# Graph attention on one core: nine transposed row tiles on TensorE in two parts, projected rows copied by ScalarE and added by GpSimd

### Which function is being tuned?

```python
# x (8, 2048, 128), adj (8, 2048, 2048), W (128, 128), a1, a2 (128, 1), bias (2048, 128), all float32
h = jnp.einsum('bnf,fo->bno', x, W)
f1 = h @ a1
f2 = h @ a2
e = f1 + jnp.swapaxes(f2, 1, 2)
e = jnp.where(e >= 0, e, 0.2 * e)
attention = jax.nn.softmax(adj * e, axis=1)
return jnp.einsum('bij,bjo->bio', attention, h) + bias[None, :, :] + x
```

### What was edited?

TensorE transposes nine row tiles, in two parts of four and five tiles; the second part spans two PSUM banks. VectorE transposes seven tiles as squares and multiplies in three parts (512, 640 and 896 columns). at_ps still has three banks. The projected chunks are no longer added by VectorE in the loop: ScalarE copies each from side_ps into the columns of yT_sb that its matmuls had read, one step after the matmuls, and GpSimd adds it to out_sb (steps 6 to 9). The second half of the dot products moves to steps 9 to 12, the second sum to step 13, and x + bias to steps 12 to 15. Between two parts of transposes TensorE now has two chunks' matmuls. The last batch's additions stay on VectorE.

```diff
--- before.py
+++ after.py
@@ -45,21 +45,26 @@
     TOTAL = B * BLOCKS
     ALL_UNITS = B * UNITS
 
-    PE_TILES = 10
+
+    PART_TILES = [4, 5, 7]
+    PE_PARTS = len(PART_TILES) - 1
+    PE_TILES = sum(PART_TILES[:PE_PARTS])
     PE_ROWS = PE_TILES * P
     PER_CHUNK = CHUNK // P
-    PE_CHUNKS = -(-PE_TILES // PER_CHUNK)
+    AT_BANKS = CHUNKS - 1
+    PART_BANK = [0, 1]
     SQ_ROWS = N - PE_ROWS
     SQUARES = SQ_ROWS // SQ
     SQ_LOADS = QUADS * SQUARES // SQ_LOAD
-    PARTS = PE_CHUNKS + 1
+    PARTS = PE_PARTS + 1
 
 
     O_STEPS = [3, 4, 5, 6]
-    RESIDUAL_STEPS = [step + 2 for step in O_STEPS]
-    DOT_STEPS = [2, 3, 4, 5, 6, 7, 8, 9]
-    SUM_STEPS = [6, 10]
-    ADD_STEPS = [10, 11, 12, 13]
+    TAKE_O_STEPS = [step + 1 for step in O_STEPS]
+    ADD_O_STEPS = [6, 7, 8, 9]
+    DOT_STEPS = [2, 3, 4, 5, 9, 10, 11, 12]
+    SUM_STEPS = [6, 13]
+    ADD_STEPS = [12, 13, 14, 15]
     FOLDED = F // 4
 
     adj_by_tile = adj.rearrange("b (t p) (s c) -> b s p t c", p=P, c=CHUNK)
@@ -104,7 +109,7 @@
         a12 = sb("a12", [P, 2])
 
         yT_ps = psum("yT_ps", [P, CHUNKS, CHUNK])
-        at_ps = psum("at_ps", [P, PE_CHUNKS, CHUNK])
+        at_ps = psum("at_ps", [P, AT_BANKS, CHUNK])
         side_ps = psum("side_ps", [P, CHUNK])
 
         weights_landed = sem("weights_landed")
@@ -139,12 +144,13 @@
         f1_stored = sem("f1_stored")
         f1_spread = sem("f1_spread")
         o_made = sem("o_made")
+        o_taken = sem("o_taken")
         o_drained = sem("o_drained")
         out_stored = sem("out_stored")
 
         code = ctx.enter_context(nc.Block())
 
-        LAST_BANKS = [at_ps[:, i, :] for i in range(PE_CHUNKS)] + [side_ps[:]]
+        LAST_BANKS = [at_ps[:, i, :] for i in range(AT_BANKS)] + [side_ps[:]]
         assert len(LAST_BANKS) == CHUNKS
 
         def wait(eng, s, value):
@@ -156,6 +162,14 @@
 
         def cols(chunk):
             return slice(chunk * CHUNK, (chunk + 1) * CHUNK)
+
+        def part_rows(part):
+            first = sum(PART_TILES[:part]) * P
+            return slice(first, first + PART_TILES[part] * P)
+
+        def at_part(part):
+            first = PART_BANK[part] * CHUNK
+            return at_ps[:].rearrange("p b c -> p (b c)")[:, first:first + PART_TILES[part] * P]
 
         def quad(q):
             return slice(q * SQ, (q + 1) * SQ)
@@ -168,7 +182,7 @@
             def load_unit(u):
                 b, s, slot = u // UNITS, u % UNITS, u % UNIT_BUFS
                 consumed = PER_UNIT * (u - UNIT_BUFS + 1)
-                wait(sp, at_made, PE_CHUNKS * consumed)
+                wait(sp, at_made, PE_PARTS * consumed)
                 sp.dma_start(adj_pe[:, slot], adj_by_tile[b, s, :, 0:PE_TILES]).then_inc(pe_landed[slot], 16)
                 wait(sp, sq_made, consumed)
 
@@ -264,6 +278,13 @@
                 pool.tensor_tensor(xn[:, k % (LAG + 1), :], x_in[:, b % 2, n, :],
                                    z_inv[:, k % 4:k % 4 + 1].broadcast_to([P, F]), ALU.mult).then_inc(xn_done, 1)
 
+            def add_o(b, part):
+                pool.wait_ge(o_taken, CHUNKS * b + part + 1)
+                pool.wait_ge(x_added, CHUNKS * b + part + 1)
+                rows = out_sb[:, rows_of(part), :]
+                pool.tensor_tensor(rows, yT_sb[:, cols(part)].rearrange("p (r o) -> p r o", o=O), rows, ALU.add
+                                   ).then_inc(o_drained, 1)
+
             pool.wait_ge(x_landed[0], 16)
             for k in range(TOTAL):
                 b, n = k // BLOCKS, k % BLOCKS
@@ -271,6 +292,8 @@
                     normalise(k - 1)
                 if n in DOT_STEPS and b + 1 < B:
                     dot(b + 1, DOT_STEPS.index(n))
+                if n in ADD_O_STEPS and b > 0:
+                    add_o(b - 1, ADD_O_STEPS.index(n))
                 if n in ADD_STEPS:
                     add_bias(b, ADD_STEPS.index(n))
             normalise(TOTAL - 1)
@@ -289,9 +312,14 @@
             def copy_yT(b, c):
 
                 act.wait_ge(mm_done, CHUNKS * (BLOCKS * b + BLOCKS - 1) + c + 1)
-                wait(act, o_made, CHUNKS * (b - 1) + c + 1)
+                wait(act, o_drained, CHUNKS * (b - 1) + c + 1)
                 act.copy(yT_sb[:, cols(c)].rearrange("p (m i) -> p m i", m=PER_UNIT),
                          yT_ps[:, c, :].rearrange("p (i m) -> p m i", m=PER_UNIT)).then_inc(yT_copied, 1)
+
+            def take_o(b, part):
+
+                act.wait_ge(o_made, CHUNKS * b + part + 1)
+                act.copy(yT_sb[:, cols(part)], side_ps[:]).then_inc(o_taken, 1)
 
             act.wait_ge(wT_made, 1)
             act.copy(wT[:], side_ps[:, 0:P]).then_inc(wT_copied, 1)
@@ -320,6 +348,8 @@
                 if n == 1 and b > 0:
                     copy_yT(b - 1, 0)
                     copy_yT(b - 1, 1)
+                if n in TAKE_O_STEPS and b > 0:
+                    take_o(b - 1, TAKE_O_STEPS.index(n))
             copy_yT(B - 1, 0)
             copy_yT(B - 1, 1)
 
@@ -327,13 +357,13 @@
         def _(dve):
             def multiply(k, part):
 
-                if part < PE_CHUNKS:
-                    dve.wait_ge(at_made, PE_CHUNKS * k + part + 1)
-                    where = slice(part * CHUNK, min((part + 1) * CHUNK, PE_ROWS))
-                    at = at_ps[:, part, 0:where.stop - where.start]
+                where = part_rows(part)
+                if part < PE_PARTS:
+                    dve.wait_ge(at_made, PE_PARTS * k + part + 1)
+                    at = at_part(part)
                 else:
                     dve.wait_ge(sq_made, k + 1)
-                    at, where = sq_t[:], slice(PE_ROWS, N)
+                    at = sq_t[:]
                 rows = block[:, k % BLOCK_BUFS, where]
                 dve.tensor_tensor_reduce(rows, at, rows, 1.0, NEG_BIG, ALU.mult, ALU.max,
                                          part_max[:, k % 4, part:part + 1]).then_inc(s_done, 1)
@@ -376,15 +406,13 @@
             for k in range(TOTAL):
                 b, n = k // BLOCKS, k % BLOCKS
                 dve.wait_ge(leaky_done, k + 1)
-                for part in range(PE_CHUNKS):
+                for part in range(PE_PARTS):
                     multiply(k, part)
                 if k > 0:
                     invert(k - 1)
                 if n in SUM_STEPS and b + 1 < B:
                     sum_dots(b + 1, SUM_STEPS.index(n))
-                if n in RESIDUAL_STEPS and b > 0:
-                    add_residual(b - 1, RESIDUAL_STEPS.index(n), side_ps[:])
-                multiply(k, PE_CHUNKS)
+                multiply(k, PE_PARTS)
                 dve.wait_ge(s_done, PARTS * (k + 1))
                 dve.tensor_reduce(neg_max[:, k % 4:k % 4 + 1], part_max[:, k % 4, :], AX_X, ALU.max, negate=True
                                   ).then_inc(max_done, 1)
@@ -393,7 +421,7 @@
             invert(TOTAL - 1)
             for c in range(2, CHUNKS):
                 dve.wait_ge(mm_done, CHUNKS * (TOTAL - 1) + c + 1)
-                dve.wait_ge(o_made, CHUNKS * (B - 2) + c + 1)
+                dve.wait_ge(o_drained, CHUNKS * (B - 2) + c + 1)
                 dve.tensor_copy(yT_sb[:, cols(c)].rearrange("p (m i) -> p m i", m=PER_UNIT),
                                 yT_ps[:, c, :].rearrange("p (i m) -> p m i", m=PER_UNIT)).then_inc(last_copied, 1)
             for c in range(CHUNKS):
@@ -401,16 +429,16 @@
 
         @code.tensor
         def _(pe):
-            def transpose_chunk(k, c):
+            def transpose_part(k, part):
                 u, m = k // PER_UNIT, k % PER_UNIT
                 slot = u % UNIT_BUFS
-                if m == 0 and c == 0:
+                if m == 0 and part == 0:
                     pe.wait_ge(pe_landed[slot], 16 * (u // UNIT_BUFS + 1))
 
-                wait(pe, s_done, PARTS * (k - 1) + c + 1)
-                for r in range(min(PER_CHUNK, PE_TILES - c * PER_CHUNK)):
-                    tile = adj_pe[:, slot, c * PER_CHUNK + r, :].rearrange("p (i m) -> p m i", m=PER_UNIT)
-                    last = pe.transpose(at_ps[:, c, r * P:(r + 1) * P], tile[:, m], ident[:])
+                wait(pe, s_done, PARTS * (k - 1) + part + 1)
+                for r in range(PART_TILES[part]):
+                    tile = adj_pe[:, slot, part_rows(part).start // P + r, :].rearrange("p (i m) -> p m i", m=PER_UNIT)
+                    last = pe.transpose(at_part(part)[:, r * P:(r + 1) * P], tile[:, m], ident[:])
                 last.then_inc(at_made, 1)
 
             def multiply_chunk(k, c):
@@ -434,7 +462,7 @@
                 if n in O_STEPS and 0 < b < B:
                     c = O_STEPS.index(n)
                     pe.wait_ge(yT_copied, CHUNKS * (b - 1) + c + 1)
-                    wait(pe, o_drained, CHUNKS * (b - 1) + c)
+                    wait(pe, o_taken, CHUNKS * (b - 1) + c)
                     multiply_W(c, side_ps[:])
 
             pe.wait_ge(ident_ready, 1)
@@ -453,16 +481,17 @@
                 last.then_inc(first_made, 1)
 
             pe.wait_ge(wa_ready, 2)
```

(13 more changed lines are left out.)

### Where does the old version spend its time?

One profiled execution on the slowest core, in us unless ns is written; L12 is line 12 of the kernel. 1 busy time (PEld: TensorE's weight loads), 2 busy tenths in 40 slices (PEclk: granted clock), 3 DMA queues, 4 the chain that ended last, 5 costly groups with the idle time before them and its releaser, 6 DMA issues.

```text
span 658.1 us, 8913 instructions
## 1 busy us (share of the span) xinstructions
PE 631.8 (96%) x2581; PEld 382.4 (58%) x2581; DVE 604.5 (92%) x1520; ACT 530.0 (81%) x422; POOL 301.2 (46%) x334
## 2 busy tenths in 40 slices
PE   4399999999999999999999999999999999999998
PEld 3355555665566555665556655666556665556554
DVE  4699999999999999899999999999999999988982
ACT  4588989679996799878997699967899679987871
POOL 0067634655265551755436653465426555120340
PEclk9589999999999999999999999999999999999999
DMA  8999979998698995998969886999859999871101
GB/s 270 295 304 293 288 267 310 284 295 282 175 314 233 297 289 179 265 281 211 309 236 288 252 261 180 283 269 267 283 147 289 268 307 302 260 230 41 64 1 64
DMA packets 166273, 160.13 MB, mean 243 GB/s; under 512 B 17232, under 2 KB 115664, under 8 KB 165328
## 3 DMA queue, kind: packets, MB, share of 16 engines
q1 hardware_dynamic: 166224, 159.56, 82.2%
HBM read 151.06 MB, written 8.45 MB: 242 GB/s over the span
## 4 chain that ended last, share of the span: by engine, by line
PE 88%; DVE 8%; SPq 3%; issue 1%; DMA 0%; DVEq 0%
PE yT_ps L422 63%; PE at_ps L413 21%; DVE block L338 4%; PE side_ps L428 3%; SPq L178 2%; DVE sq_t L347 2%; DVE out_sb L365 1%; DVE f_new L359 1%; PE at_ps L428 0%; DMA adj_sq<-in_adj_dram 0%; DVE part_max L338 0%; DVE z_inv L352 0%; SPq L172 0%; SPq L185 0%; SPq L204 0%
## 5 line engine op out<-in xcount | busy, mean ns | idle before, releaser
L422 PE MATMUL yT_ps<-block,xn 128*128 128x512 f32 x1024 | 503.7, 595 | 0.0
L313 ACT ACTIVATE block<-block,neg_max 128x2048 f32<-128x2048 f32 x128 | 256.6, 2005 | 105.3 <-DVE neg_max L389 105.1
L413 PEld LDWEIGHTS at_ps<-ident,adj_pe 128*128 128x128 f32 x1280 | 211.1, 202 | 178.9 <-issue 154.5
L286 ACT ACTIVATE block<-f_all,f_new 128x2048 f32<-128x2048 f32 x128 | 254.8, 1991 | 1.0 <-DVE f_new L372 1.0
L264 POOL TENSOR_TENSOR xn<-x_in,z_inv 128x128 f32<-128x128 f32 x128 | 106.0, 828 | 306.3 <-DVE z_inv L352 299.0
L338 DVE CUSTOM_DVE_ANT_0 block<-at_ps,block 128x512 f32<-128x512 f32 (+1 forms) x384 | 213.7, 599 | 21.9 <-PE at_ps L413 20.7
L413 PE MATMUL at_ps<-ident,adj_pe 128*128 128x128 f32 x1280 | 214.6, 284 | 12.7 <-DVE part_max L338 10.5
L347 DVE STREAM_TRANSPOSE sq_t<-adj_sq 128x768 f32<-128x768 f32 x128 | 210.3, 1643 | 6.5 <-DMA adj_sq<-in_adj_dram 6.5
L422 PEld LDWEIGHTS yT_ps<-block,xn 128*128 128x128 f32 x1024 | 169.8, 195 | 66.1 <-issue 63.6
L338 DVE CUSTOM_DVE_ANT_0 block<-sq_t,block 128x768 f32<-128x768 f32 x128 | 145.5, 1137 | 0.0
L242 POOL TENSOR_TENSOR products<-x_in,wa_rows 128x512 f32<-128x512 f32 x56 | 72.5, 1294 | 5.9 <-DMA x_in<-in_x_dram 5.9
(11 more groups left out here) (23 smaller groups left out, 44.3 us busy)
## 6 DMA issues: line engine op xcount, KB each, us to landing
adj_pe<-in_adj_dram SPq DMA_DIRECT2D x32, 2560.0 KB, 11.4
adj_sq<-in_adj_dram SPq DMA_DIRECT2D x768, 64.0 KB, 5.1
x_in<-in_x_dram SPq DMA_DIRECT2D x8, 1024.0 KB, 5.5
f_all<-f_dram SPq DMA_DIRECT2D x7, 1024.0 KB, 4.9
out_dram<-out_sb SPq DMA_DIRECT2D x7, 1024.0 KB, 5.6
bias_sb<-in_L_gnn_bias_dram SPq DMA_DIRECT2D x1, 1024.0 KB, 5.6
out_dram<-out_sb SPq DMA_DIRECT2D x4, 256.0 KB, 2.1
f_dram<-f_new SPq DMA_DIRECT2D x7, 8.0 KB, 5.4
```

The source lines that it names most:

```text
L286: act.activation(block[:, k % BLOCK_BUFS, :], f1_all[:, b % 2, :], ACT.Prelu, bias=f_new[:, b % 2, 1, n:n + 1], scale=1.0, alpha=SLOPE).th ...
L313: act.activation(E, E, ACT.Exp, bias=neg_max[:, k % 4:k % 4 + 1], scale=1.0, accum_out=z_sum[:, k % 4:k % 4 + 1]).then_inc(exp_done, 1)
L413: last = pe.transpose(at_ps[:, c, r * P:(r + 1) * P], tile[:, m], ident[:])
L422: pe.matmul(yT_ps[:, c, :], xn[:, k % (LAG + 1), :], block[:, k % BLOCK_BUFS, cols(c)], start=(n == 0), stop=(n == BLOCKS - 1)).then_inc(m ...
```

### What were the times without the change?

| what | value |
|---|---|
| time, median of 3 runs | 660.3 us (659.76 to 662.48) |
| the profiled execution's own time, and its span | 659.89 us, 658.1 us |
| busy: TensorE, VectorE, ScalarE, GpSimd | 96%, 92%, 81%, 46% |
| the same in the stretch from 120 to 360 us | 238.43, 230.50, 198.84, 124.01 of 240 us |
| DMA share of the 16 engines, span; 120 to 360 us | 82.2%; 0.90 |
| chain that ended last: PE, DVE | 88%, 8% |
| VectorE adds a projected chunk from side_ps to out_sb (L365) | 29 times, 679 ns each |
| VectorE reads a part's maximum (L338, second instruction) | 512 times, 94 ns each |
| ScalarE copies 512 columns from PSUM (L293) | 30 times, 579 ns each |
| ScalarE leaky; exponential; reading its sum | 1991; 2005; 187 ns |
| GpSimd adds 512 columns, x + bias (L257) | 32 times, 1349 ns each |

### Did it help?

The kernel now needs 0.76% more time.

The changed kernel takes 665.8 us (median of six runs), the kernel before 660.3 us in the same comparison: a ratio of 1.0076, with a 95% interval of 1.0056 to 1.0096. It is slower by about 5 us, and it was forecast to be 12 us faster. (One of the six runs fell into a slow state, 816.89 us with a granted clock of 0.75, and is not in the ratio; the others took 664.79 to 666.72 us, median 665.4 us.) The profiled execution took 664.79 us, its span is 663.0 us.

The account below looks back on a forecast made before the run. TensorE was taken as the bound, VectorE close behind at 75.6 us: 78.2 - 1.9 = 76.3 us per batch, 76.6 with waits. That is 1.6 us less, 13 us over eight batches: 648 us, range 639 to 661 us.

Parts of the forecast that it names:

- The step on TensorE's gain: On TensorE, one transpose fewer per block saves 0.12 us: 1.9 us per batch, 15 us over 128 blocks.
- the term for waits: TensorE and VectorE, nearly equal, wait for each other now and then: TensorE's 76.3 us per batch becomes 76.6.
- The other side: VectorE, with longer transposes and GpSimd busy, becomes the limit at about 79 us per batch, about 667 us; slower: 0.11.

Follow-up runs that it names:

- the two orders alone: Changed kernel with ScalarE taking side_ps before the leaky sums: 656.5 us; separately, with ScalarE copying two yT chunks before step 1's leaky sums: 660.9 us.

### Why was the prediction wrong?

**The main cause, shown.** Every batch after the first has two places at which TensorE waits for a copy on ScalarE: the turn of the batch, where ScalarE empties yT_ps, and the last of four projections, where it empties side_ps. 3.2 us per batch were lost at them; the waits at the same places cost 0.9 us before. When the same ScalarE instructions were put in another order, with no work taken away, the kernel fell from 665.8 to 645.7 us (0.979 of the kernel before), batches took 75.1 to 75.9 us instead of 78.6, and TensorE had no idle time between 120 and 360 us.

**The step on TensorE's gain was right.** The prediction took 0.12 us from each block for the transpose that TensorE loses. Undisturbed blocks are 4.49 us apart instead of 4.61.

**The step that failed was the term for waits.** The prediction summed each engine's work over a batch, found 76.3 us for TensorE, 75.6 for VectorE and 72 for ScalarE, and allowed 0.3 us for their waiting for each other, on top of the 0.9 us that TensorE's 78.2 us before already held. The waits came to 3.2 us. So the change added 2.3 us of waiting per batch, which is more than the 1.9 us that the transpose gives back, and a batch took 78.6 us where 76.6 was forecast: 12 us over the six middle batches, of 17 us between forecast and measurement. The sums themselves erred by little that matters: VectorE was busy 73.9 us of a batch and ScalarE 67.3, by their shares from 120 to 360 us. Sums over a batch do not see the waits, for each engine here works through its list in order: an instruction that is short itself can stand behind two long ones. The timeline of ScalarE in the changed kernel at the last projections, with the multiply on VectorE that it waited for:

```profile
289.20 2.15 DVE L368 CUSTOM_DVE_ANT_0 block<-sq_t,block 128x896 f32<-128x896 f32 x1
291.58 2.00 ACT L341 ACTIVATE block<-block,neg_max 128x2048 f32<-128x2048 f32 x1 [2.60 <-DVE neg_max L417]
293.49 0.19 ACT L341 ACTIVATION_READ_ACCUMULATOR block<-block,neg_max 128x1 f32 x1
293.58 1.99 ACT L309 ACTIVATE block<-f_all,f_new 128x2048 f32<-128x2048 f32 x1
295.48 0.56 ACT L322 COPY yT_sb<-side_ps 128x512 f32<-128x512 f32 x1
```

VectorE is late with the maximum, the exponential (2.00 us) and the leaky sums (1.99 us) follow, and only then is side_ps copied out. TensorE's next projection needs that bank, and stands for 1.32 us. With this copy alone put ahead of the leaky sums the kernel took 656.5 us. Before the change VectorE emptied the bank, and the wait cost 0.77 us. With ScalarE emptying it but ten tiles left on TensorE the wait cost 0.9 us, so most of its growth to 1.55 us needs the moved tile as well.

**Why the turn of the batch became a wait.** There TensorE's first matmuls of a batch need yT_ps, which ScalarE empties in four copies, two behind the leaky sums of one step and two behind the next exponential. Before, VectorE needed 4.2 us in a light step (one without a projection, an addition, a sum or a collision with GpSimd) and TensorE 4.6, so VectorE made up 0.4 us per step and reached the turn level with TensorE: its maximum fell at 259.46, TensorE's block began at 259.57. Now it needs 4.4 us against 4.49, makes up 0.1 us, and is delayed twice more shortly before the turn, in step 10 (5.03 us), where GpSimd's addition, pushed back by a dot product, holds the multiply of the squares off (1.60 us instead of 1.07), and by the second sum in step 13 (5.03 us). It comes 1.1 us behind TensorE (264.54 against 263.42), the copies come as late, and the block at the turn takes 6.11 us. With the moves made but ten tiles left on TensorE the turn cost 0.15 us and the kernel took 661.2 us, so the wait at the turn needs the moved tile. With the tile moved but the sum left in step 10 and the additions on VectorE the block at the turn still took 5.4 to 6.5 us, so the late sum is not needed for that wait; which share it has was not tried by itself.

**The rest of the loss is at the start.** The prediction counted the first batch like the others, 1.6 us less, though no projection is made in it and VectorE begins it behind TensorE. VectorE's light steps grew from 4.2 to 4.4 us, its first maximum came 0.9 us later, and the first leaky sums of the second batch waited 3.6 us for f1, whose transfer stood behind 28 loads of squares. The stretch up to the second batch became 4.4 us longer. The chain of work that ended last, from 27 to 98 us, before and then after:

```profile
by line: PE yT_ps L422 69.2%; PE at_ps L413 24.5%; DVE block L338 4.1%; DVE sq_t L347 2.2%; issue 0.1%; DVE z_inv L352 0.1%; DVE part_max L338 0.1%; DVE neg_max L389 0.1%
by line: SPq L192 78.1%; DMA f_all<-f_dram 7.1%; issue 7.0%; DMA f_dram<-f_new 4.0%; ACT block L309 2.8%; SPq L186 2.0%; SPq L199 0.6%; SPq L230 0.6%
```

In the first batch it went from TensorE to the queue of SyncE, which issues the loads of squares (L192): 28 instead of 24 for four blocks, at 0.43 us and more each. The prediction had no term for the issuing. Sending f1 earlier took 1.7 us off the first batch, but the kernel took 665.2 us, which the measurement can't tell from 665.8; so that wait is read from the trace and not shown as a cause of the time. The chain of that stretch then still ran through SyncE's loads for 79.9%. With ten tiles left on TensorE, and so 24 loads, it stayed on TensorE and the first batch took 72.5 us; no run changed the number of loads alone.

**The other side, as the prediction told it,** was 667 us through VectorE, with longer squares and with GpSimd holding it off, as the limit. The number is near by luck, the mechanism is not: 645.7 us was reached with both in place. VectorE's lateness is one link of the chain (33% of it). It became a loss only because the copies stood behind long ScalarE instructions. The share of the DMA engines from 120 to 360 us, 0.90 before and 0.91 after, played no part there: in the kernel that took 645.7 us it was 0.93.

**The tile and the moves belong together.** The tile alone took 681.3 us, the moves alone 661.2 us, the two together 665.8 us. With the additions on VectorE, and the dot products and x + bias in their old steps, most batches took 80 us; about 7.6 of the 681.3 us are one wait of GpSimd for the store of the outputs, which did not arise in the changed kernel, where x + bias begins two steps later.

### What carries over to other kernels?

When two engines have nearly equal work, do not sum them over the period: write down by how much the second engine lags at each place where the first depends on it, and how much of the lag a light step makes up. A copy that frees a PSUM bank for TensorE belongs ahead of long ScalarE work that nobody waits for yet; moving such copies took no work here and was worth about 20 us. And repair such waits together, since with only one gone the lead can run into the next: the two orders alone gave about 9 and 4.5 us, both about 20 us.

### What did the runs show of the hardware?

VectorE and GpSimd held each other off here, and which of them started first decided which one paid. In the changed kernel's timeline:

```profile
288.77 0.40 POOL L278 TENSOR_TENSOR xn<-x_in,z_inv 128x128 f32<-128x128 f32 x1 [1.63 <-DVE z_inv L382]
289.13 1.27 POOL L285 TENSOR_TENSOR out_sb<-yT_sb,out_sb 128x512 f32<-128x512 f32 x1
...
309.12 0.82 DVE L368 CUSTOM_DVE_ANT_0 block<-at_ps,block 128x640 f32<-128x640 f32 x1
309.32 1.27 POOL L285 TENSOR_TENSOR out_sb<-yT_sb,out_sb 128x512 f32<-128x512 f32 x1
...
294.65 1.06 DVE L368 CUSTOM_DVE_ANT_0 block<-sq_t,block 128x896 f32<-128x896 f32 x1
294.80 1.17 POOL L278 TENSOR_TENSOR xn<-x_in,z_inv 128x128 f32<-128x128 f32 x1 [4.39 <-DVE z_inv L382]
```

GpSimd's scaling takes 0.40 us when it starts ahead of the multiply of the squares, and 1.17 us when it starts behind it. The multiply takes 1.06 us when it is first, and 2.15 us (the row at 289.20 above) when GpSimd's addition has started 0.07 us earlier. The multiply that reads one of its operands from PSUM is not slowed: 0.82 us, with GpSimd's addition under way for most of it. The Trainium skill, in "SBUF — State Buffer", section "SBUF: two separate sides", calls the port pair of the two engines an exclusive lock that the first to start holds for the whole instruction, and counts a VectorE instruction with two SBUF inputs among those that take it. The trace agrees: 2.15 us is close to the 1.20 us that were left of the addition and the multiply's own 1.07. What I had not expected is how an instruction of 0.67 us turns the order round. A sum ahead of the multiply lets GpSimd finish its scaling and start the long addition first, so the step costs 1.1 us more than the sum itself.
